# Eight-core Trainium2 transformer block: loads of later stages issued a stage ahead, and rows for the attention over all keys issued mostly by one queue

## The edit

- `attend_local`: its six constants are in tiles allocated outside (`NearConstants`), loaded by SyncE in `cross_attention`.
- `experts`: its seven weights and constants are in outer tiles (`RouterWeights`), loaded by SyncE in `attend_local`.
- `attend_all`: its projection weights and the bias tables of heads 0 and 1 are in outer tiles (`AllRows`), loaded by SyncE in `project_heads` C.
- The waits for these loads at the head of the three stages are gone; each stage that issues such loads waits for them on SyncE at its end.
- `attend_all`: ScalarE issues the key rows of group 0 alone; SyncE issues the rest, before the tables of heads 2 and up.
- `attend_local`: for the first two pairs of quads ScalarE issues half of the DMAs that put the row maxima into `qst`; before, SyncE issued all eight.

```diff
+class NearConstants:
+    def __init__(self, tile, w):
+        self.eye, self.identb = tile("a_eye", [P, 2, P], BF16), tile("a_identb", [P, P], BF16)
+        self.masks, self.masksT = tile("a_masks", [P, 2, 2, P], BF16), tile("a_masksT", [P, 2, 4, P], BF16)
+        self.wo, self.bo = tile("a_wo", [P, D]), tile("a_bo", [1, D])
+        self.w = w
+    def loads(self):
+        w = self.w
+        return [(dst[:], w[name]) for dst, name in ((self.eye, "eye_halves"), (self.identb, "identb"),
+                                                    (self.masks, "band_halves"), (self.masksT, "band_turned"),
+                                                    (self.wo, "Awo"), (self.bo, "Abo"))]
+class RouterWeights:
+    def __init__(self, tile, w, joined, joined_b):
+        self.wg, self.earlier, self.first = tile("e_wg", [P, E]), tile("e_earlier", [P, NT]), tile("e_first", [P, E])
+        self.upper, self.ones = tile("e_upper", [P, P]), tile("e_ones", [P, P])
+        self.w12, self.b12 = tile("e_w12", [P, E * D]), tile("e_b12", [E, D])
+        self.w, self.joined, self.joined_b = w, joined, joined_b
+    def loads(self):
+        w = self.w
+        return [(dst[:], w[name]) for dst, name in ((self.wg, "e_wg"), (self.earlier, "earlier"), (self.first, "first"),
+                                                    (self.upper, "upper"), (self.ones, "ones"))] + \
+            [(self.w12[:], self.joined), (self.b12[:], self.joined_b.rearrange("a (e d) -> (a e) d", e=E))]
+class AllRows:
+    BT = N + (WT - 1) * P
+    def __init__(self, tile, w, bias):
+        self.wo, self.bo, self.bt = tile("c_wo", [P, D]), tile("c_bo", [1, D]), tile("c_bt", [P, 2, self.BT])
+        self.w, self.bias = w, bias
+    def table(self, h):
+        a = self.bias[h:h + 1, (TB - WT) * P:(TB - WT) * P + self.BT]
+        return self.bt[:, h % 2], bass.AP(a.tensor, a.offset, [[1, P], [1, self.BT]])
+    def loads(self):
+        return [self.table(0), self.table(1), (self.wo[:], self.w["Cwo"]), (self.bo[:], self.w["Cbo"])]
...
         def _(sp):
+            for dst, src in later:
+                sp.dma_start(dst, src).then_inc(s["later"], 16)
             for c in range(NC_):
                 sp.wait_ge(s["low"], c + 1)
                 for part in range(SP3):
                                  parts[:, c, part]).then_inc(s["stored"], 16)
             sp.wait_ge(s["stored"], 48 * NC_)
+            if later:
+                sp.wait_ge(s["later"], 16 * len(later))
         @block.tensor
         def _(pe):
...
     with ExitStack() as ctx:
         m = Memory(nc, ctx, "a_")
-        eye, identb = m.sb("eye", [P, 2, P], BF16), m.sb("identb", [P, P], BF16)
-        masks, masksT = m.sb("masks", [P, 2, 2, P], BF16), m.sb("masksT", [P, 2, 4, P], BF16)
-        wo, bo, ones = m.sb("wo", [P, D]), m.sb("bo", [1, D]), m.sb("ones", [1, P])
...
+        def load_rows(queue, k, sides):
+            t = k // 2
+            queue.wait_ge(s["rows_sb"], k + 1)
+            for r, l in itertools.product(sides, range(4)):
+                at = (r * 4 + l) * KINDS * SP3
+                queue.dma_start(qst[r * SIDE + KS:r * SIDE + KR, (k % 2) * 4 + l, t * P:(t + 1) * P],
+                                rows[at:at + KINDS * SP3, k % 2]).then_inc(s["rows"], 16)
         @block.sync
         def _(sp):
-            for dst, name in ((eye, "eye_halves"), (identb, "identb"), (masks, "band_halves"), (masksT, "band_turned"),
-                              (wo, "Awo"), (bo, "Abo")):
-                sp.dma_start(dst[:], w[name]).then_inc(s["loaded"], 16)
             sp.wait_ge(s["zeros"], 2)
             for r in range(2):
                 sp.dma_start(kglob[r * SIDE + KS:r * SIDE + KR, :, 0:NGLOB],
                              w["global_rows"].broadcast_to([KINDS * SP3, H // 2, NGLOB])).then_inc(s["glob_rows"], 16)
+            for dst, src in later:
+                sp.dma_start(dst, src).then_inc(s["later"], 16)
             for k in range(QUADS // 2):
-                t = k // 2
-                sp.wait_ge(s["rows_sb"], k + 1)
-                for l in range(8):
-                    r, pair = l % 2, (k % 2) * 4 + l // 2
-                    at = (r * 4 + l // 2) * KINDS * SP3
-                    sp.dma_start(qst[r * SIDE + KS:r * SIDE + KR, pair, t * P:(t + 1) * P],
-                                 rows[at:at + KINDS * SP3, k % 2]).then_inc(s["rows"], 16)
+                load_rows(sp, k, range(1 if k < 2 else 2))
+            sp.wait_ge(s["later"], 16 * len(later))
         @block.tensor
         def _(pe):
-            pe.wait_ge(s["loaded"], 6 * 16)
             pe.wait_ge(s["const"], 1)
...
                     act.wait_ge(s["rows"], half_ready(k - 2))
                 act.activation(rows[:, k % 2], psM[0:8 * KINDS * SP3, 0:P], ACT.Copy).then_inc(s["rows_sb"], 1)
+                if k < 2:
+                    load_rows(act, k, (1,))
             def tokens_out(t):
...
...
         @block.sync
         def _(sp):
-            sp.dma_start(wo[:], w["Cwo"]).then_inc(s["loaded"], 16)
-            sp.dma_start(bo[:], w["Cbo"]).then_inc(s["loaded"], 16)
-            load_row_group(sp, qk_parts, qst, kst, 0, (0,), rows[0])
-            for h in range(H):
-                if h >= 2:
-                    sp.wait_ge(s["maxes"], WT * (h - 1))
-                a = bias[h:h + 1, (TB - WT) * P:(TB - WT) * P + BT]
-                sp.dma_start(bt[:, h % 2], bass.AP(a.tensor, a.offset, [[1, P], [1, BT]])).then_inc(s[f"table{h % 2}"], 16)
-                if h == 1:
-                    for g in range(1, ROW_GROUPS):
-                        load_row_group(sp, qk_parts, qst, kst, g, (0,), rows[g])
+            for g in range(ROW_GROUPS):
+                load_row_group(sp, qk_parts, qst, kst, g, (0, 1) if g else (0,), rows[g])
+            for h in range(2, H):
+                sp.wait_ge(s["maxes"], WT * (h - 1))
+                sp.dma_start(*rest.table(h)).then_inc(s[f"table{h % 2}"], 16)
                 if h >= H - len(later):
                     sp.dma_start(*later[h - H + len(later)]).then_inc(s["later"], 16)
             sp.wait_ge(s["later"], 16 * len(later))
         @block.tensor
         def _(pe):
-            pe.wait_ge(s["loaded"], 32)
             pe.wait_ge(s["const"], 3)
             def score(n):
         @block.scalar
         def _(act):
-            for g in range(ROW_GROUPS):
-                load_row_group(act, qk_parts, qst, kst, g, (1,), rows[g])
+            load_row_group(act, qk_parts, qst, kst, 0, (1,), rows[0])
             for i in range(items + LAG + 4):
                 n = i - LAG
...
                     h, t = divmod(i, WT)
                     dve.wait_ge(s["scores"], i + 1)
-                    if t == 0:
-                        dve.wait_ge(s[f"table{h % 2}"], 16 * (h // 2 + 1))
+                    if t == 0 and h >= 2:
+                        dve.wait_ge(s[f"table{h % 2}"], 16 * (h // 2))
                     if i >= 2:
                         dve.wait_ge(s["probs"], i - 1)
...
             load_paired_rows(sp, qk_parts, qst, kst, w["band_rows"], s["rows"])
+            for dst, src in later:
+                sp.dma_start(dst, src).then_inc(s["later"], 16)
             sp.wait_ge(s["rows"], PAIRED_ROWS)
+            sp.wait_ge(s["later"], 16 * len(later))
         @block.tensor
         def _(pe):
...
-def experts(nc, V, YS, ident, w, scale1, scale2, joined, joined_b):
+def experts(nc, V, YS, ident, scale1, scale2, router):
...
     with ExitStack() as ctx:
         m = Memory(nc, ctx, "e_")
-        w12, b12 = m.sb("w12", [P, E * D]), m.sb("b12", [E, D])
-        wg, ones, first = m.sb("wg", [P, E]), m.sb("ones", [P, P]), m.sb("first", [P, E])
-        upper = m.sb("upper", [P, P])
+        w12, b12, wg, ones = router.w12, router.b12, router.wg, router.ones
...
             chain own""".split()}
         block = ctx.enter_context(nc.Block())
-        @block.sync
-        def _(sp):
-            for dst, name in ((wg, "e_wg"), (earlier, "earlier"), (first, "first"), (upper, "upper"), (ones, "ones")):
-                sp.dma_start(dst[:], w[name]).then_inc(s["weights"], 16)
-            sp.dma_start(w12[:], joined).then_inc(s["weights"], 16)
-            sp.dma_start(b12[:], joined_b.rearrange("a (e d) -> (a e) d", e=E)).then_inc(s["weights"], 16)
-
         @block.tensor
         def _(pe):
-            pe.wait_ge(s["weights"], 7 * 16)
-
             def turn(g):
...
             per = lambda t, n=NT: t.rearrange("p (t a) -> p t a", a=1).broadcast_to([P, n, E])
             G = psG[:, 0:NT * E].rearrange("p (t e) -> p t e", e=E)
-            dve.wait_ge(s["weights"], 7 * 16)
             dve.wait_ge(s["logits"], groups)
...
             load_and_normalize(nc, w, V, X, XN, ident, side, scale1, scale2, bias, joined, joined_b,
                                near_rows.loads() + cross.loads() + all_rows.loads())
+            router = RouterWeights(keep, w, joined, joined_b)
             with ExitStack() as first:
```

(55 more changed lines are left out.)

## What the kernel has to compute

```python
x = L0_attn_x
xn = layernorm(x)
x = x + L0_attn(xn) + L0_ffn(xn)
xn = layernorm(x)
x = x + L1_attn(xn) + L1_ffn(xn)

def L0_attn(x):      # three softmaxes per head, averaged, then projected
    local  = attend(q, k, v, mask=abs(i - j) <= 128)
    topk   = attend(q, k[top], v[top])        # 256 keys a head, chosen by a learned score
    glob   = attend(q, k[:64], v[:64])
    return ((local + topk + glob) / 3) @ Wo.T + bo

def L0_ffn(x):       # a small attention across batches, then experts
    y1 = ln(x + mha(x))
    gates = softmax(y1 @ wg)                  # E = 8, best one, capacity limited
    y = gate * ((y1 @ w1[e] + b1[e]) @ w2[e] + b2[e])
    return ln(y1 + y)

def L1_attn(x):      # attention over all keys with a bias by relative position
    scores = q @ k.T / sqrt(8) + bias[h, i - j]
    return softmax(scores) @ v @ w_out + b_out
```

## Baseline

| | before |
|---|---|
| measured time, median of 3 | 1336.88 us (1334.48 to 1339.84) |
| profiled execution's own time | 1337.03 us |
| its span, slowest core (core 4) | 1335.2 us |
| spans of the eight cores | 1324.3 to 1335.2 us |
| mean granted TensorE clock by core | 0.896 to 0.906 |
| busy on core 4: TensorE / VectorE / ScalarE / GpSimd | 83% / 72% / 57% / 41% |
| DMA, mean over the span | 52 GB/s |

### Profiler output for the unedited kernel

One profiled execution on the slowest core, in us unless ns is written; L12 is line 12 of the kernel. 1 busy time (PEld: TensorE's weight loads), 2 busy tenths in 40 slices (PEclk: granted clock), 3 DMA queues, 4 the chain that ended last, 5 costly groups with the idle time before them and its releaser, 6 DMA issues. The chain is left out here.

```text
span 1335.2 us, 43235 instructions; the slowest of 8 cores (1324.3 to 1335.2 us)
## 1 busy us (share of the span) xinstructions
PE 1110.7 (83%) x16917; PEld 779.4 (58%) x16917; DVE 963.6 (72%) x2489; ACT 762.0 (57%) x1823; POOL 549.2 (41%) x907
## 2 busy tenths in 40 slices
PE   3737776799986803899998699999999999999985
PEld 1525564466655402466665367777777777777764
DVE  5279977777740773588884598888888888988851
ACT  1123421466662001577773377788787888877862
POOL 2124421111111020000000587788887888877850
PEclk9878978799996756699998699999999999999995
DMA  8232000000000003423220311213122122121110
GB/s 237 66 72 59 1 1 19 3 5 4 5 4 21 0 0 98 123 84 108 99 77 7 131 38 30 82 57 92 32 63 84 31 67 83 36 63 31 31 27 11
DMA packets 51206, 69.54 MB, mean 52 GB/s; under 512 B 12656, under 2 KB 42874, under 8 KB 50060
## 3 DMA queue, kind: packets, MB, share of 16 engines
q1 hardware_dynamic: 50044, 65.19, 17.1%
q10 hardware_dynamic: 960, 1.57, 0.5%
HBM read 46.58 MB, written 4.13 MB: 38 GB/s over the span
## 5 line engine op out<-in xcount | busy, mean ns | idle before, releaser
L847 POOL TENSOR_TENSOR w_turned<-w_tc,w_tsn 128x512 f32<-128x512 f32 x120 | 152.8, 1273 | 8.3 <-DVE w_tsn L722 8.2
L471 PE MATMUL w_psQK<-w_wqkv,w_xsT 128*128 128x512 f32 x240 | 129.0, 620 | 9.7 <-DVE w_tsn L722 9.0
L1343 ACT ACTIVATE a_prT<-a_psE 128x512 f32<-128x512 f32 (+1 forms) x192 | 100.9, 579 | 61.5 <-PE a_psE L1186 60.3
L644 ACT ACTIVATE w_pr<-w_psS,w_nmax 128x64 f32<-128x64 f32 x480 | 111.3, 314 | 42.4 <-DVE w_nmax L737 41.8
L875 POOL TENSOR_TENSOR w_qk<-w_turned,w_rn 128x512 f32<-128x512 f32 x120 | 128.0, 1066 | 8.0
L1617 DVE CUSTOM_DVE_ANT_0 c_z<-c_ps,c_bt 128x1024 f32<-128x1024 f32 x80 | 97.1, 1215 | 14.0 <-DMA c_bt<-bias 13.8
L1591 ACT ACTIVATE c_pr<-c_z,c_nmax 128x1024 f32<-128x1024 f32 x80 | 91.2, 1141 | 25.5 <-DVE c_nmax L1617 25.4
L830 POOL MEMSET w_qkT<- 128x512 f32 x1 | 0.5, 524 | 230.2 <-POOLq L74 230.2
L1534 PEld LDWEIGHTS c_ps<-ident,c_pr 128*128 128x128 f32 x640 | 72.8, 147 | 36.1 <-issue 32.7
L719 DVE TENSOR_TENSOR w_tc<-w_psQK,w_rot 128x512 f32<-128x512 f32 x120 | 81.8, 681 | 15.5 <-ACT w_sq L612 15.1
L1534 PE MATMUL c_ps<-ident,c_pr 128*128 128x128 f32 x640 | 92.7, 291 | 0.0
(11 more groups left out here) (348 smaller groups left out, 2926.0 us busy)
## 6 DMA issues: line engine op xcount, KB each, us to landing
c_bt<-bias SPq DMA_DIRECT2D x16, 768.0 KB
w_vs<-w_v SPq DMA_DIRECT2D x120, 96.0 KB, 2.0
w_wqkv<-Wqkv_dram SPq DMA_DIRECT2D x5, 1536.0 KB, 7.2
w_wo<-Wo_dram SPq DMA_DIRECT2D x6, 512.0 KB
w_vs<-w_v SPq DMA_DIRECT2D x96, 32.0 KB, 1.9
V<-x_dram SPq DMA_DIRECT2D x4, 512.0 KB, 6.5
ln_w1T<-e_w1T_dram SPq DMA_DIRECT2D x1, 2048.0 KB
ln_w<-e_w_dram SPq DMA_DIRECT2D x1, 2048.0 KB
```

Source lines behind the costliest of these rows:

```text
L471: pe.matmul(psQK[:], xsT[:, WIN + t * P:WIN + (t + 1) * P], wqkv[:, b, u, 0:2 * GW], start=True, stop=True)\
L644: e = act.activation(pr[:, n % PR, c, keys], psS[:, c, keys], ACT.Exp, bias=nmax[:, n % 2, c, f:f + 1])
L847: pool.tensor_tensor(turned[:, n % 3], tc[:, n % 2].rearrange(flat), tsn[:, n % 2].rearrange(flat), ALU.add)\
L1343: act.activation(prT[:, j % 2, u, 0:width], psE[n % BANKS][:, 0:width], ACT.Exp).then_inc(s["probs"], 1)
```

## Forecast, written ahead of the run

Each core was taken as a chain of blocks, bound at stage heads by the load the first instruction awaits. Gains of 4.2 + 6.2 + 1 + 8 - 1, about 18.5 us, made 1318.4 us; predicted 1318.5, range 1311 to 1327.

## Timing with the edit

The kernel now needs 0.87% less time.

| | before | changed |
|---|---|---|
| measured time, median of 5 each | 1338.46 us (1334.48 to 1339.84) | 1325.91 us (1323.41 to 1328.88) |
| ratio to before, 95% interval | | 0.9913 (0.9889 to 0.9937) |
| spans of the eight cores in the profile | 1324.3 to 1335.2 us | 1314.0 to 1324.1 us |
| busy PE / DVE / ACT on the profiled core | 83% / 72% / 57% | 84% / 73% / 58% |

The kernel became 12.6 us faster by the medians. The predicted 1318.5 us was 7.4 us too low; the time lies inside the range of 1311 to 1327 us. Of the 7.4 us, 1.6 are the kernel before itself: the prediction started from its median of three, 1336.88 us, and the median of five is 1338.46 us. The other 5.8 us are gain that did not come.

A forecast was written before the change was run, and what follows sets the result against it.

The forecast's parts named there:

- the wait that the experts no longer have: Experts: loads start at 412.96, the first transpose at 419.24, and nothing else holds it; about 6.2 us gained.
- The head of the local attention: Local attention: with its constants already there, the first matmul starts right behind the memset; about 4.2 us gained.
- The halved issue of row maxima: Local attention: halving the issue touches two of nine waits on row maxima, 9.8 us together; 1 us gained.
- The start of the attention over all keys: Attention over all keys: without tables and with fewer ScalarE key-row DMAs, rows at about 529, VectorE at about 530; 8 us gained.
- The tables under the projection: Projection before the attention over all keys: its two added tables may push its stores back; 1 us taken off.
- The strongest way to the other side: Long matmul stages get a lower TensorE clock, or tables delay the projection's last stores; time ends near 1345 us.

## Afterwards

### Why the time fell by 12.6 us and not by 18.4

**The main cause** of the gain is the wait that the experts no longer have. Between the end of the local attention and the experts' first transpose the kernel before stood still for 7.4 us, waiting for seven loads that it had only then issued; the changed one needs 1.2 us. With this part alone on the kernel before, the gap fell by the same 6.2 us, no stage behind it gave time back, and the kernel took 0.9941 of its time (0.9919 to 0.9964). The prediction had 6.2 us for it, and was right.

**The head of the local attention: right, 4.2 us.** The prediction took the first matmul, released by the last constant, to start right behind the memset. It did: 0.2 us after the stage's start instead of 4.4. With SyncE issuing all row DMAs, and the expert loads in this stage both times, the stage took 191.8 us with the constants at its head and 187.6 us with them early: all 4.2 us arrive. With ScalarE issuing its half, as in the changed kernel, they don't: putting the constants back at the head took the stage from 189.4 to 191.9 us, so 2.4 us arrive. The two parts of the change do not simply add up, and the next paragraph says where they meet.

**The halved issue of row maxima: wrong in sign.** The prediction counted 1 us gained, because two queues issue eight DMAs in less time. The first turned score did come 1.2 us sooner. What the step left out is that the second queue is ScalarE's, and by the second set the exponentials have begun: four issues take 3.14 us, and no exponential runs meanwhile. PE then waits 2.05 us, and the stretch behind takes 173.0 us instead of 170.0. Given back to SyncE, the stage takes 187.6 us, against 189.4 to 190.7 us in the four kernels that issue half by ScalarE and have the constants early: a net cost of 2.3 us, most of what the local attention lost behind its head.

The stall of 2.05 us is not that cost by itself, as the four combinations show (means over the cores, us; the last row is the mean of four kernels):

| constants | row DMAs of the first two sets | whole stage | first turned score to end | of it at 1.2 GHz |
|---|---|---|---|---|
| at the head | SyncE | 191.8 | 169.6 | 17.4 |
| at the head | half by ScalarE | 191.9 | 170.7 | 18.9 |
| early | SyncE | 187.6 | 170.0 | 18.5 |
| early | half by ScalarE | 189.8 | 173.4 | 25.8 |

The stall is there in both rows with ScalarE, and only the last row is long. What goes with the length is the clock. ScalarE's issues delay its rise in both cases: from about 7 to 11 us behind the first turned score with the constants at the head, from 8 to 12 us with early ones. Some 20 to 24 us behind that score the clock falls again. With SyncE issuing all it stays down for 3.4 us with early constants and for 3.4 or 6.8 us with late ones; with ScalarE and late constants it does not fall there on seven of eight cores; with ScalarE and early constants it stays down for 6.8 us on 30 of 32 cores. The two that missed this dip ran the same local attention, with the same stall, and needed 169.6 and 170.0 us at 16.0 and 16.4 us of half clock, where the other 30 needed 171.2 to 176.0 us at 22.5 to 33.1. Here is one of the two (core 0 of the kernel that holds the later row groups back) and then core 2 of the changed kernel, from the first turned score to the stage's last addition. The columns are the stretch, its length, PE, PEld, DVE, ACT and POOL busy, clock, DMA share and GB/s:

```profile
235.90:405.40 169.50, 149.98 (x2979) 97.68 (x2973) 110.34 (x247) 107.93 (x223) 20.70 (x74) 0.95 0.02 4
```

```profile
233.10:405.80 172.70, 154.77 (x2979) 99.97 (x2975) 110.37 (x248) 108.10 (x223) 20.79 (x75) 0.92 0.02 4
```

So TensorE's clock carries most of the cost, and stall and early start set it off together: 7.3 us more at half clock than with SyncE issuing all are 3.7 us of work at the full rate, and the stretch is 3.4 us longer. The first three rows are one execution each, and equal code gave 189.4 to 190.7 us for the stage, so the 0.1 us between the first two can't be told from one microsecond. Why the clock falls for longer, or not at all, in one combination and not in another, no run here shows. Ahead of its first rise PE was busy for 5.94 of 8 us with ScalarE's issues, at 0.50 throughout, and without them for 7.99 us of the same 8, in which the clock reached a mean of 0.62. The Trainium skill's page "TensorE: Matmul & The Clock Gate" says, in its Part 1 on the clock gate, that TensorE is slowed by default and that its own activity lifts the throttle; this trace agrees, with the clock at 0.50 in the thinner stretch and 0.62 in the full one.

**The rest of the local attention's loss is smaller than what the runs can tell.** The expert loads beside it make 191.8 us of 191.2, and equal code scatters by up to 1.3 us.

**The start of the attention over all keys: the wrong step.** The prediction had the rows of the first four heads at 6 us after the stage's start, where core 4 of the kernel before had them at 11, and VectorE 8 us sooner, because it took the tables and ScalarE's 18 later key-row DMAs as what held them. They didn't: in the mean over the cores the first score came at 11.2 us instead of 10.4, and VectorE gained 2.2 us. The first group's rows are twelve DMAs onto 8 partitions each, 0.64 MB together. The two kernels read, from the start of that stage to VectorE's first addition, before and changed (the last two columns are DMA share and GB/s):

```profile
523.10:538.20 15.10, 1.86 (x4) 0.43 (x4) 1.10 (x3) 0.00 (x0) 0.00 (x0) 0.50 0.72 160
```

```profile
511.60:524.00 12.40, 1.09 (x3) 0.42 (x4) 1.18 (x4) 0.00 (x0) 0.00 (x0) 0.50 0.50 78
```

Without the tables the DMA share is exactly one half and the rate 78 GB/s. 0.64 MB at 78 GB/s are 8.2 of the 11.3 us that core 4 waits; the twelve issues take 2.1 us, in part beside it. With all later groups held back, the rows still came at 10.7 us; with half of the bytes in the first group, at 6.0 us; with the tables back in front, at 11.9 us. So bytes at the rate of this shape set most of the start: the later rows are worth 0.5 us of it and the tables 0.7 us. Halving the group brought 5.2 us, more than the 4.1 us that 0.32 MB take at 78 GB/s; the rest is not explained. The Trainium skill, "DMA: Bandwidth & Descriptors", in its section on why a DMA increments its semaphore by 16, says that a DMA uses the largest number of engines, at most 16, that divides the outermost dimension of both sides. Both sides are 8 here, the 8 channels of a head, so that means 8 of 16, and the traces agree: share 0.50 with rows alone, 0.72 with tables of 128 partitions beside them. What the tables did cost was what lay behind the rows, and that is where this stage gained: VectorE followed PE's score by 4.1 us before and by 1.0 us now.

**The tables under the projection: nothing, where 1 us was taken off.** They moved there in about 5 us and were done before the first store. From the experts' first transpose to the attention over all keys the kernels took 103.8 and 103.6 us:

```profile
DMA  0002889999969999999862000000000000200000
GB/s 0 0 0 98 295 344 418 393 418 418 319 270 393 467 442 442 442 393 418 311 199 66 8 0 0 0 0 0 0 0 0 0 0 0 66 0 0 0 0 0
```

This is core 4 of the changed kernel, ten us from 489.3 us on in slices of 0.25 us. The first store is issued at 501.3 us. The strongest way to the other side, a lower clock over the long stages, did not come about: the windowed layers have a granted clock of 0.96 in both kernels and take 596.5 and 596.2 us.

**In sum:** 6.2 us at the experts, 1.8 us in the local attention (4.2 from its constants, minus 2.3 for ScalarE's issues), and 1.8 us in the attention over all keys. Another 0.6 us lies ahead of the local attention, where the change only adds loads, and 0.5 us in the rest; both are within the scatter. These 10.9 us are one execution's means over the cores; the medians give 12.6 us, with an interval of 8.4 to 14.9 us. The time ended 1.1 us inside the range's upper end, and that it did is the width of the range and not its reasoning: the attention over all keys gave 1.8 us where 8 were counted, and the halved issue lost where it was to gain.

### What to carry to other kernels

Look at what a stage's first instruction waits for, and move those loads a stage ahead: the head's wait is then gained one for one where nothing behind it gives time back, as at the experts (6.2 us of 6.2), and in part where something does, as in the local attention (2.4 us of 4.2 beside ScalarE's issues). Before counting a gain at a second wait, ask for its bytes and its shape: rows that go to 8 partitions moved at 77 to 83 GB/s with nothing else in flight, and only fewer bytes in the first group brought them much sooner. An issue moved to a second queue is paid by that queue's engine; where the engine has work by then, four issues can cost more than they save. Parts of a change can also meet in the clock: the same stall cost 2.3 us behind an early start and nothing measurable behind a late one, so measure them together.

### What the runs showed of the hardware that was not expected

- DMAs from DRAM onto 8 partitions held the DMA share at 0.50 and moved at 77 to 83 GB/s by themselves, and at 78 GB/s over 12.4 us with others of their kind queued behind; 1.5 MB onto 128 partitions moved at 270 to 467 GB/s. Put in front of the later row DMAs, those tables delayed the first rows by 0.7 us only.
- One issue of a small DMA from SBUF to SBUF took ScalarE 0.79 us (3.14 us for four) and SyncE 0.70 us. The first twelve issues of rows from DRAM in the changed kernel took SyncE 0.30 us and ScalarE 0.32 to 0.38 us each.
- With the same matmuls in the local attention, the time at half clock behind the first turned score grew from 16.3 to 25.4 us, and over the whole stage from 36.8 to 40.3 us, though the stage's head had become shorter.
- The same local attention, on 32 cores in four kernels, had one dip of the clock 6.8 us long on 30 cores and none there on two; the two were 1.2 to 6.4 us faster over the stretch than any of the others.
